# Graph network, last pass over the edges: last two groups of three tiles and one, padded indices 0 to 122, node network at other offsets

**Profile.** One profiled execution on the slowest core, in us unless ns is written; L12 is line 12 of the kernel. 1 busy time (PEld: TensorE's weight loads), 2 busy tenths in 40 slices (PEclk: granted clock), 3 DMA queues, 4 the chain that ended last, 5 costly groups with the idle time before them and its releaser, 6 DMA issues.

```text
span 1031.8 us, 13340 instructions
## 1 busy us (share of the span) xinstructions
PE 798.1 (77%) x4388; PEld 554.4 (54%) x4388; DVE 416.3 (40%) x1590; ACT 243.1 (24%) x423; POOL 442.3 (43%) x481
## 2 busy tenths in 40 slices
PE   2579999999999999999066866775685595696674
PEld 0235555555444555546065855655674585594572
DVE  6999999981000011112273232233232233223221
ACT  2587666760000000001011111111111111111111
POOL 2160000001010000000677777777777777777772
PEclk9569999999999999999676586687776757757766
DMA  2300110120000000000844334334334334433421
GB/s 90 99 2 12 12 13 2 13 50 23 1 1 1 1 1 20 11 11 15 164 130 113 103 115 113 104 104 124 95 91 136 105 94 124 115 92 115 114 52 35
DMA packets 46283, 67.42 MB, mean 65 GB/s; under 512 B 15908, under 2 KB 25861, under 8 KB 45954
## 3 DMA queue, kind: packets, MB, share of 16 engines
q1 hardware_dynamic: 29763, 37.63, 13.6%
q0 software_dynamic: 13312, 27.29, 10.5%
q10 hardware_dynamic: 3135, 1.60, 0.5%
HBM read 63.18 MB, written 3.30 MB: 64 GB/s over the span
## 4 chain that ended last, share of the span: by engine, by line
POOL 37%; PE 34%; DVE 13%; issue 13%; DMA 2%; ACT 1%; POOLq 0%; ACTq 0%; SPq 0%; DVEq 0%
POOL f_adj L474 37%; PE f_ps L953 24%; DVE f_region L529 3%; DVE f_region L531 3%; DVE f_region L527 3%; DVE f_region L533 2%; PE f_ps L927 2%; PE f_ps L928 2%; PE f_ps L864 1%; PE f_ps L857 1%; DMA f_rcntT<-in_dst_pt 1%; PE f_ps L895 1%; PE f_ps L939 1%; PE f_ps L872 1%; PE f_ps L879 1%
## 5 line engine op out<-in xcount | busy, mean ns | idle before, releaser
L474 POOL DMA_INDIRECT f_adj<-table,f_table_idx x416 | 394.0, 947 | 253.5 <-DMA table<-f_region 127.0
L953 PE MATMUL f_ps<-f_adj,f_parts 125*128 125x500 fp8e4 (+1 forms) x1575 | 331.0, 352 | 0.0
L1035 PE MATMUL f_ps<-f_adj 128*128 128x94 f32 (+20 forms) x984 | 189.8, 357 | 150.7 <-DVE f_adj L641 128.8
L1035 PEld LDWEIGHTS f_ps<-f_adj 128*128 128x128 f32 x984 | 176.6, 272 | 175.7 <-DVE f_adj L641 138.3
L953 PEld LDWEIGHTS f_ps<-f_adj,f_parts 125*128 125x128 bf16 x1575 | 143.4, 97 | 129.9 <-issue 10.8
L738 DVE TENSOR_TENSOR f_adj<-f_ps,f_adj 128x512 f32<-128x512 f32 x104 | 71.8, 690 | 331.2 <-issue 260.1
L984 PE MATMUL f_ps<-f_We,f_region 128*128 128x128 f32 x832 | 163.8, 362 | 0.8 <-DVE f_region L592 0.8
L844 ACT ACTIVATE f_adj<-f_adj 128x512 f32<-128x512 f32 x104 | 65.5, 629 | 414.1 <-DVE f_adj L738 413.7
L984 PEld LDWEIGHTS f_ps<-f_We,f_region 128*128 128x128 f32 x832 | 149.7, 270 | 0.9 <-issue 0.9
L759 ACT CAST f_adj<-f_ps 128x500 f32 x213 | 125.9, 591 | 48.8 <-PE f_ps L864 36.2
L463 POOL CAST f_parts<-f_rest 125x512 bf16<-125x512 f32 (+1 forms) x21 | 12.6, 598 | 266.7 <-DVE f_rest L553 266.2
(11 more groups left out here) (118 smaller groups left out, 367.9 us busy)
## 6 DMA issues: line engine op xcount, KB each, us to landing
f_region<-in_edge_attr_T SPq DMA_DIRECT2D x104, 256.0 KB, 2.8
f_adj<-table,f_table_idx POOLq DMA_INDIRECT x416, 2.6
f_xT<-in_xT SPq DMA_DIRECT2D x1, 1562.5 KB, 6.5
f_adj<-inv SPq DMA_DIRECT2D x1, 1562.5 KB, 7.9
table<-f_region SPq DMA_DIRECT2D x6, 250.0 KB
out<-f_xT SPq DMA_DIRECT2D x6, 250.0 KB, 2.3
f_rcntT<-inv SPq DMA_DIRECT2D x5, 250.0 KB, 4.0
f_parts<-in_x ACTq DMA_DIRECT2D x1, 812.5 KB
```

What stands on the lines that cost most here:

```text
L474: pool.indirect_dma_start(out=rows[:, g % RW, j * D:(j + 1) * D], out_offset=None, in_=table, in_offset=bass.IndirectOffsetOnAxis(ap=table ...
L953: ins = pe.matmul(ps[:, dense_ps(i):dense_ps(i) + width(c)], parts[0:NP, (l % 2) * 3 + p, b, :], adj[0:NP, b, lo:hi].bitcast(F8), start=b ...
L1035: ins = pe.matmul(agg_ps(c, lo, hi), msg[:, g % MS, j * D:(j + 1) * D], onehot[:, g % OH, j, at_lo:at_lo + hi - lo], start=opens and j == ...
```

**Starting point.**

| | before |
|---|---|
| time, median of 3 runs | 1035.15 us (1034.8 to 1036.34) |
| profiled execution | 1033.57 us, its span 1031.8 us |
| busy PE / DVE / ACT / POOL | 798.1 / 416.3 / 243.1 / 442.3 us |
| chain that ended last, by engine | POOL 37%, PE 34%, DVE 13%, issue 13% |
| L474 gathers | 416, 947 ns each |
| PE, DVE, ACT, POOL busy in 900 to 1000 us | 69.04, 29.99, 13.74, 75.62 us |

**Reference program.**

```python
h = jnp.maximum(_layernorm(x), 0.0)
...
def _mlp(x, W1, b1, W2, b2):
    h = jax.nn.gelu(x @ W1 + b1, approximate=False)
    return h @ W2 + b2
messages = _mlp(x[src] + edge_attr, We1, be1, We2, be2)
aggregated = jax.ops.segment_sum(messages, dst, num_segments=x.shape[0])
x = x + _mlp((1.0 + eps) * h + aggregated, Wu1, bu1, Wu2, bu2)
```

**Modification.** The last four tiles, one group before, become a group of three tiles (412 to 414) and a group of one (415), so there are 105 groups; windows and bounds of the input check follow. The padded source indices are 0 to 122 and no longer all 0. The node network's steps SUM, UP and ACTIVE are placed two groups after the chunk's last group where it was three, DOWN three where it was four, ADD three where it was five. TAKE, MIX and STORE stay at 1, 2 and 9. The wait before L738 counts the gathers by the sizes of the groups.

```diff
--- before.py
+++ after.py
@@ -50,9 +50,10 @@
                     min(groups - 1, -(-(e + self.MARGIN) * n_edges // (n_nodes * per)) - 1) for e in self.node_end]
         self.FT = -(-n_edges // P)
         self.FTG = 4
-        self.FG = -(-self.FT // self.FTG)
+        self.FG = -(-(self.FT - 1) // self.FTG) + 1
         self.SLOPE = P * self.FTG * n_nodes / n_edges
-        self.window = [(max(0, int(g * self.SLOPE) - self.MARGIN - 1),
+        self.LAST = (self.FT - 1) * P * n_nodes / n_edges
+        self.window = [(max(0, int(min(g * self.SLOPE, self.LAST)) - self.MARGIN - 1),
                         min(n_nodes, int((g + 1) * self.SLOPE) + self.MARGIN + 3)) for g in range(self.FG)]
         self.W = max(hi - lo for lo, hi in self.window)
         self.node_group = [max(g for g in range(self.FG) if self.window[g][0] < e) for e in self.node_end]
@@ -70,8 +71,11 @@
     def cols(self, c):
         return c * self.NBC * self.NP, self.node_end[c]
 
+    def tile(self, g):
+        return min(g * self.FTG, self.FT - 1) if g < self.FG else self.FT
+
     def tiles(self, g):
-        return min(self.FTG, self.FT - g * self.FTG)
+        return self.tile(g + 1) - self.tile(g)
 
     def pieces(self, g):
         lo, hi = self.window[g]
@@ -200,7 +204,7 @@
     HEAD = s.DT * s.NX
     EA, RW, ZS, PR, MS, OH, AG = 5, 6, 4, 3, 5, 5, 2
     AHEAD, OH_AHEAD = 3, 2
-    TAKE, MIX, SUM, UP, ACTIVE, DOWN, ADD, STORE = 1, 2, 3, 3, 3, 4, 5, 9
+    TAKE, MIX, SUM, UP, ACTIVE, DOWN, ADD, STORE = 1, 2, 2, 2, 2, 3, 3, 9
     END = G + STORE + 1
     with ExitStack() as ctx:
         k = {}
@@ -355,7 +359,7 @@
             return ps[:, o:o + s.tiles(g) * D]
 
         def edge_columns(g):
-            return t["edge_attr_T"][:, g * T * P:(g * T + s.tiles(g)) * P]
+            return t["edge_attr_T"][:, s.tile(g) * P:s.tile(g + 1) * P]
 
         def agg_ps(c, lo, hi):
             o = (ZS + c % AG) * BANK - s.cols(c)[0]
@@ -473,7 +477,7 @@
                         pool.wait_ge(pre_ready, g - RW + 1)
                     pool.indirect_dma_start(
                         out=rows[:, g % RW, j * D:(j + 1) * D], out_offset=None, in_=table,
-                        in_offset=bass.IndirectOffsetOnAxis(ap=table_idx[:, g * T + j:g * T + j + 1], axis=0),
+                        in_offset=bass.IndirectOffsetOnAxis(ap=table_idx[:, s.tile(g) + j:s.tile(g) + j + 1], axis=0),
                     ).then_inc(gathered[g % RW], 16)
 
         @block.vector
@@ -639,7 +643,7 @@
                     dve.wait_ge(agg_done, g - OH + 1)
                 for j in range(s.tiles(g)):
                     ins = dve.tensor_scalar(onehot[:, g % OH, j, 0:hi - lo], iota[:, 0:hi - lo], float(lo),
-                                            dst_abs[:, g * T + j:g * T + j + 1], ALU.add, ALU.is_equal)
+                                            dst_abs[:, s.tile(g) + j:s.tile(g) + j + 1], ALU.add, ALU.is_equal)
                 ins.then_inc(oh_ready, 1)
 
             def node_scale(c):
@@ -678,13 +682,13 @@
                 over(L2[:, 0:DG], -1.0, F2[:, 1:DG + 1])
                 over(F2[:, 1:DG + 1], s.DW, F2[:, 0:DG])
                 over(F, -1.0, L)
-                dve.tensor_scalar(bound[0:1, 0, :], iota[0:1, 0:G], s.SLOPE, -float(s.MARGIN), ALU.mult,
-                                  ALU.add).then_inc(flagged, 1)
+                dve.tensor_scalar(bound[0:1, 0, :], iota[0:1, 0:G], s.SLOPE, s.LAST, ALU.mult, ALU.min
+                                  ).then_inc(flagged, 1)
                 dve.tensor_scalar(bound[0:1, 1, :], iota[0:1, 0:G], s.SLOPE, s.SLOPE + s.MARGIN, ALU.mult,
                                   ALU.add).then_inc(flagged, 1)
                 dve.wait_ge(flagged, 2)
                 dve.wait_ge(tile_in, 32)
-                over(bound[0:1, 0, :], 0.0, group_ends[0:1, 0, :])
+                over(bound[0:1, 0, :], s.MARGIN, group_ends[0:1, 0, :])
                 over(group_ends[0:1, 1, :], 0.0, bound[0:1, 1, :])
                 small = [(0, 0.0, ALU.is_gt), (NT - 1, float(N - s.DW), ALU.is_lt)]
                 small += [(s.DT * (g + 1), float(e), ALU.is_lt) for e, g in zip(s.node_end, s.build_group) if g + 1 < GB]
@@ -731,7 +735,7 @@
                     if g + OH_AHEAD < G:
                         window_onehots(g + OH_AHEAD)
                     dve.wait_ge(z_ready, g + 1)
-                    dve.wait_ge(gathered[g % RW], 16 * (T * (g // RW) + s.tiles(g)))
+                    dve.wait_ge(gathered[g % RW], 16 * sum(s.tiles(h) for h in range(g % RW, g + 1, RW)))
                     if g >= PR:
                         dve.wait_ge(msg_ready, g - PR + 1)
                     w = s.tiles(g) * D
@@ -1595,10 +1599,10 @@
     a["dst_next"] = np.concatenate([dst[1:], dst[-1:]]).reshape(125, -1)
     pad = -dst.size % P
     a["edge_attr_T"] = np.pad(ea.T, ((0, 0), (0, pad)))
-    a["src_tiles"] = np.pad(src, (0, pad)).reshape(-1, P).T
+    a["src_tiles"] = np.concatenate([src, np.arange(pad, dtype=src.dtype)]).reshape(-1, P).T
     a["dst_tiles"] = np.pad(dst, (0, pad), constant_values=-1).reshape(-1, P).T
-    group = 4 * P
-    a["group_ends"] = np.concatenate([dst[0::group], dst[group - 1::group], dst[-1:]])[None]
+    starts = np.append(np.arange(0, dst.size - P, 4 * P), dst.size // P * P)
+    a["group_ends"] = dst[np.concatenate([starts, starts[1:] - 1, [dst.size - 1]])][None]
     for n in SAGE:
         a["L0_gnn_" + n + "T"] = a.pop("L0_gnn_" + n).T
     return {n: np.ascontiguousarray(v) for n, v in a.items()}
```

**Estimate beforehand.** GpSimd's gathers, one each 1.25 us, were taken to bound the edge pass. In the tail, 3.4 us of gains met the new order's waits, less 0.3, for 0 to +1 us; forecast 1035.3 us, range 1033.2 to 1036.9.

**After the run.** New time over old: 1.0016, so close to no change.

| | before | after |
|---|---|---|
| time, median | 1035.2 us (1033.52 to 1037.64, 35 runs) | 1037.18 us (1033.4 to 1039.21, 34 runs) |
| profiled execution, its span | 1033.57 us, 1031.8 us | 1036.12 us, 1034.2 us |
| last gather starts | 1013.37 us | 1013.29 us |
| last step of VectorE ends | 1024.40 us | 1026.51 us |
| from the one to the other | 11.03 us | 13.22 us |

The ratio of after to before is 1.0016, 95% interval 1.001 to 1.0023: 1.0 to 2.4 us slower. On the 1035.15 us of before, known ahead of the prediction, that is 1036.8 us. The two medians differ by 2.0 us, which lies in that interval.

A forecast was written before the change was run, and what follows sets the result against it.

The forecast's parts named there:

- Only the tail can move, the gathers set the pace: Edge pass: GpSimd's 416 gathers, one each 1.25 us, stay; only the tail after the last gather, at 1013.37, can change.
- Three things taken alone: Tail: other indices 0.7 us, a one-tile last group about 1.5, chunk 5's Wu2 product some 1.3; together 3.4 us off.
- The indices are worth 0.7: Last gather: consumed 3.5 us after its start against 2.8 for group 102's, so other padded indices may give 0.7 us.
- The new order gives it all back: Tail: chunk 5's network goes ahead of the last groups, its VectorE addition (0.74 us) before group 103's; end 1024.7 to 1025.7.
- Group 102's one-hot sums to 1016.8, Wu2 done by 1017.9 to 1018.8, chunk 6's network 3.7 us: Tail: sums end at 1016.8, Wu2 takes 1.04 or 2.00 us, chunk 6's network needs about 3.7 us after the last sums.
- 0.3 off for one We1 product less ahead of group 100's sums: Tail: the smaller group 103 has one We1 product less ahead of group 100's sums, taking 0.3 us off the end.
- The sum, 0 to +1 us: Whole tail: net change against the 1024.40 us end before, 0 to +1 us; within 0.2% given 0.74.
- The way to the other side: Tail: waits overlap better, TensorE holds full clock, most of the 3.4 us stays, 1032.0 us; over 0.2% faster given 0.17.

**Why the prediction was right, and where its sizes were off.**

The main cause of the measured outcome, 0.16% slower (1.0 to 2.4 us): chunk 5's network was placed ahead of the last two groups' work, and VectorE's addition for chunk 5 then waited for its Wu2 product until 1019.40 us, 5.31 us idle, while the rows for the last two additions had been in for 4 us. With that one addition put back behind the groups and all else as in the changed kernel, the time was 0.9985 of before and the tail, from the last gather's start to VectorE's last step, 11.12 us in place of 13.22. With the new offsets alone the time was 1.0014 of before, with the split of the last groups and the distinct indices alone 0.9964. So of the 0.52% between the last two forms of the changed kernel (new offsets, 1.0016, and old ones, 0.9964) that one addition accounts for about 0.31; the other moved steps, and TensorE's clock, are in the rest.

The forecast was 1035.3 us and no change beyond 0.2%. The measured 1036.8 us lies 0.1 us inside the upper end of its range, 1036.9, and the interval of the measurement (1036.2 to 1037.5 us) passes that end. The mechanism was right; its cost came out too small, as follows.

- **Only the tail can move, the gathers set the pace.** Right: one gather each 1.25 us, from 493.5 to 1013.29 us (before 493.8 to 1013.37), although TensorE was busy 13 us longer. All the loss came behind the last gather.
- **Three things taken alone are worth 3.4 us: 0.7 for the indices, 1.5 for a last group of one tile, 1.3 for chunk 5's Wu2 product no longer in front of chunk 6's network.** The total held: with the old offsets, the split and the new indices gave 3.7 us (2.4 to 5.1) by the ratio, 2.95 in the traces. The parts (which add up to 3.5) did not come out so: in the traces they were 1.0, 0.4 and 1.5, since the Wu2 product now stood between group 103's one-hot sums and the last group's, which waited for it. That Wu2 ran at the full clock there, 1.06 us against 2.00, is luck for the total.
- **The indices are worth 0.7.** The landing of the last gather fell from 3.50 to 2.43 us, 1.07. With the indices alone the kernel took 0.9987 of before, 0.4 to 2.2 us off, which holds 0.7.
- **The new order gives it all back, because VectorE's addition for chunk 5 stands ahead of group 103's.** This is what happened. Its first steps came at their times: chunk 5's sum on VectorE forecast to 1013.3, measured 1013.29; group 102's addition 1014.1, measured 1014.10; its Gelu to 1015.7, measured 1015.68.
- **Group 102's one-hot sums to 1016.8, Wu2 done by 1017.9 to 1018.8, chunk 6's network 3.7 us: mis-sized.** The sums lasted to 1017.6, Wu2 to 1019.37, the last network, from ScalarE's copy on, took 4.12 us. The two terms that were too small are TensorE's: the granted clock was 0.53 between 1015.8 and 1019.4 and 0.52 from 1022.7 on (close to the lower level, 1.2 GHz), where the sum had taken the times of before for the same products, partly at the full clock: 84 columns in 1.80 us against 1.09, 125 columns in up to 0.79 against 0.49. Wu2 itself took 1.95 us, inside the 1.04 to 2.00 of the forecast; it ended late because the sums ahead of it did. In the kernel before, the clock was 1.00 in 1012.6 to 1014.6 and 0.97 from 1022.5 to 1024.4.
- **0.3 off for one We1 product less ahead of group 100's sums.** Not there: they started 0.39 earlier, at 1002.39, but took 3.67 us against 3.53, and group 101's Gelu, which has to wait for its own addition and on which the next sums wait, ended at 1007.5 as before.
- **The sum, 0 to +1 us.** It was +2.1 in the traces and 1.7 by the ratio (1.0 to 2.4). The mechanism was right. Most of what is missing is TensorE's clock (an estimated 0.7 for the sums, 1.80 less 1.09, and 0.4 for the last network, 4.12 less 3.7) and the 0.3.
- **The way to the other side, waits that overlap and the full clock, 1032.0 us.** It did not come: the wait of 5.31 us did not overlap, and in the traced run TensorE was at its lower clock for the sums of group 102, Wu2 and most of the last network.

The lines behind these readings, of the kernel before and then of the changed one:

```profile
1012.63 1.09 PE L1035 MATMUL f_ps<-f_adj 128*128 128x84 f32 x8
...
1023.53 0.49 PE L1009 MATMUL f_ps<-f_hT,f_Wu 128*128 128x125 f32 x2 [0.46 <-ACT f_hT L838]
```

```profile
1015.83 1.80 PE L1039 MATMUL f_ps<-f_adj 128*128 128x84 f32 x8 [1.38 <-ACT f_adj L848]
...
1019.40 0.74 DVE L662 SCALAR_TENSOR_TENSOR f_xT<-f_ps,f_bu,f_xT 128x500 f32<-128x500 f32 x1 [5.31 <-PE f_ps L1013]
...
1025.34 0.79 PE L1013 MATMUL f_ps<-f_hT,f_Wu 128*128 128x125 f32 x2 [0.46 <-ACT f_hT L842]
```

The granted clock in the trace of the changed kernel was 1.00 up to 1015.8 us, with TensorE idle for the last 1.38 of them, and 0.50 from 1016.2 to 1019.4, with TensorE busy for 3.16 of 3.20 us; from 1019.4 to 1022.4 it was 0.99 to 1.00 again, and TensorE idle up to 1021.3. The Trainium skill, "TensorE: Matmul & The Clock Gate", section "What's actually happening", says that the default is the throttled state, 1.2 GHz, and that activity releases the full 2.4 GHz. The trace agrees as far as it goes: the clock came back behind the busy stretch, and the same 500 columns of Wu2 took 1.95 us here and 1.06 in the kernel with the old offsets. What made it fall at 1016 us is not shown.

What stays open: of the 34 runs of the changed kernel, five lie under 1034.2 us and 25 above 1036.7, while the kernel before spreads over 1033.5 to 1037.6. The granted clock as a mean over the whole execution does not tell them apart (0.820 to 0.835 in the five, 0.804 to 0.835 in the others). Six products of the path wait on one another between 1007.6 and 1019.4 us, so a run in which they have the full clock could be some microseconds shorter; no profile caught such a run, and this is argued, not shown.

**What to carry to other kernels.**

Work that is off the critical path still has a place in each engine's order, and putting it earlier, with a wait for another engine in it, can put it on the path: here a 0.74 us addition held back two others whose data were there. Before moving a chain of steps nearer, follow for the last groups which engine would stand at which wait, and leave room between a product and the step that reads it. Where a gather is padded, give the padding different rows (alone it took 0.4 to 2.2 us off here), and let the last group be small where its steps end the kernel (with the rows, 2.4 to 5.1 us off). Both are worth nothing while something else ends last: with the new order the kernel was 1.0014 of before without them and 1.0016 with them.

**What the runs showed of the hardware.**

- A gather of 128 rows of 512 bytes, 123 of them the same row, landed 3.50 us after its start, with different rows 2.43; its traffic lasted ten slices of 0.1 us against three or four, for the same bytes, in two and four profiles.
- TensorE's clock differed between the traces in the same products: the first network product of chunk 5, Wu1, took 1.04 us before, 1.11 after, and 2.03 in the kernel that differs from the changed one in one VectorE step. For one product that is up to 1.0 us, as much as a part of the change is worth.
- From the first of the 416 gathers to the last it was 519.5 us before and 519.8 after, but 520.8 to 523.2 in the four profiles of the experiments, which is not explained; the kernel with only the offsets changed has the longest gather at 1527 ns, before 1139. The timed medians do not follow this (the kernel with the longest row but one was the fastest), so a tail is better counted from the last gather's start than from the span.
